# A block of eight batches on one core: the first norm's batch, the order of SyncE's transfers, and the prologue

## The chip, the cores and the metric

The kernel runs on one core of a Trainium2 chip. The time is device microseconds of one execution. A core has five engines with a queue each: PE multiplies matrices, DVE (VectorE) and ACT (ScalarE) work on SBUF and on PE's accumulator banks, POOL (GpSimd) works on SBUF, and SP (SyncE) only issues transfers. Each queue runs its instructions in order, and a wait on a semaphore holds up everything behind it in that queue.

## The reference

`x` is 8 batches of 1024 rows of 256 floats. The block computes

```python
x = x + attention(layernorm(x))        # 16 heads of 16, causal, rotary on q and k, out @ Wo.T
x = x + int8_ffn(layernorm(x), rhs)    # rows scaled by their absmax/127, rounded, @ rounded rhs, scaled back
```

The rotary step takes pairs of channels: `r1 = x1*cos - x2*sin`, `r2 = x1*sin + x2*cos`. The attention is `softmax(q k^T / 4)` over the keys at or before the query, times `v`.

## The kernel before, in words

**Batches and slots.** Batches run one after the other. A batch has 4 groups of 4 heads. A group is 12 slots (`COMBOS`, one slot for a block of up to 512 queries and 128 keys), so a batch has 48 slots, numbered 0 to 47; group g starts at slot 12g. In each slot PE computes the scores of the next slot's four heads (L541) into a ring of three banks, ACT takes the exponential (`probs`, L706), POOL masks the slots on the diagonal (L1135: slots 0 to 3, 5, 7, 9 and 11 of each group), and PE adds the values of the slot before (L559).

**Maxima.** The softmax subtracts the exact maximum of each row, which is found before the group's scores are computed. PE computes the scores a first time in 39 fills of three banks (L574, L577), DVE takes the maximum of each (L841), and `negate_max` (L848 to L854) turns them into rows that PE transposes (L607), ACT copies (L741) and a transfer places in the operand (`max_rows`). The fills of group g+2 begin in slot 7 of group g (`AHEAD`), 16 of the 39 fall there and 23 in slots 0 to 6 of group g+1.

**Side work.** Tables written by hand place the rest in the slots. `SIDE` is PE's, each element using one accumulator bank, `side_bank`, that must be emptied before the next element: `xt` (transpose the normalised input of the next batch, 4), `qk` (projections, 4 for heads 0 to 7, half 0, and 4 for half 1), `v` (4), `mx` (the maxima), and for the batch before `wo`, `tq`, `ff` (output projection, quantised rows and the second matmul). ACT empties `xt`, `qk`, `v`, `mx` at the end of the next slot, DVE the others. `VECTOR_SIDE`, `SCALAR_SIDE` and `POOL_SIDE` say in which slot, behind which fill or exponential, DVE, ACT and POOL do theirs: `stats`, `aggr`, `shift` (L864 to L882) and `norm` (L752) are the first norm of the next batch; `sums` inverts the softmax's sums (L888), `scale` multiplies them in (L892); `add`, `row_*`, `shift_rows`, `amax`, `finish` are of the batch before, as are ACT's `rows` (L762), `scaled` (L769) and `quant`.

**Rotary.** A half has four pieces (q and k, two column halves), and a piece seven POOL operations of 128x512 (`rope`, L1110), of which the last five split the result into three bf16 parts. Each piece needs its channels swapped by a transfer (`swap_pairs`, L373). `ROPE_AT` spreads the 28 operations of a half over the slots: half 0 of the next batch in slots 14 to 25, half 1 in 30 to 46. The parts are stored to DRAM (`store_parts`, L380), and `load_stack` (L399) loads them as the operands of a group: six transfers, 1.5 MB. A group's operand can be loaded once its scores of the batch before are done.

**SyncE's order** is written out in `run` under `block.sync`. A body b begins with `load_x(b+1)`, `load_stack(b, 2)`, `load_stack(b, 3)`, then `move_out(b-1, 3)` (L410, L412: the last group's output and sums), `load_residual`, `spread_recips` (L418 to L425: inverted sums to DRAM and back, broadcast). DVE's `sums` for the last half of batch b-1 stands in slot 5 of batch b.

**Ends.** The first body has no work of a batch before it (`tail` false), the last none of a next (`ahead` false). A prologue does the norm, projections and rotary of batch 0, the 39 fills of its group 0 and the first 16 (`EARLY`) of group 1, and after the last body an end does the output side of batch 7.

## Time and profile before

| | us |
|---|---|
| median of 3 runs (lowest, highest) | 1491.71 (1486.98, 1499.35) |
| profiled execution | 1491.35, span 1489.6 |
| PE busy in the span | 1265.1 (85%) |
| DVE, ACT, POOL busy | 977.9, 889.0, 798.3 |
| PE's mean granted clock | 0.938 of full speed |

Busy time is the union of an engine's instructions. The span is what one execution took on the engines; the time adds what lies around it. PE's clock has two levels, and the granted share says how the stretch was divided between them.

### The profile page before, as it was taken

The numbers are of one execution on the slowest core, as the hardware profiler recorded it, in microseconds if no ns is written. First come the engines' busy times: TensorE is split into PE (matmuls) and PEld (weight loads), VectorE is DVE, ScalarE is ACT, GpSimd is POOL, SyncE is SP. The second block draws the span as 40 slices with busy tenths as digits, with TensorE's granted clock in tenths as the row PEclk, the third lists the DMA queues.
The fourth block names the chain that finished last, engine by engine and source line by source line (L and its number), as shares of the span: only waits on it lengthen the run. The fifth ranks groups of instructions, "written<-read, shape, count | busy, mean of one in ns | idle before, by whom it ended". The sixth has DMA issues, their size and how long they took to land.

```text
span 1489.6 us, 23300 instructions
## 1 busy us (share of the span) xinstructions
PE 1265.1 (85%) x8032; PEld 544.5 (37%) x8064; DVE 977.9 (66%) x1951; ACT 889.0 (60%) x1985; POOL 798.3 (54%) x822
## 2 busy tenths in 40 slices
PE   4478989798997989798997989988997989979844
PEld 2223334243442434243342434333442434424212
DVE  4087656668775686767776777767676677757514
ACT  2107656566775576565766666655765666746743
POOL 3782758247661858338581668528681476611212
PEclk9759999899998999999999999999998999989986
DMA  4355162812754164711736145621727127440130
GB/s 134 88 113 97 51 135 70 175 33 61 150 121 97 51 117 110 168 30 55 158 96 138 50 82 135 144 65 47 151 72 175 33 62 151 95 93 1 49 69 29
DMA packets 82404, 139.67 MB, mean 94 GB/s; under 512 B 11120, under 2 KB 63600, under 8 KB 76144
## 3 DMA queue, kind: packets, MB, share of 16 engines
q1 hardware_dynamic: 79216, 137.66, 40.5%
q8 instruction: 65, 1.06, 0.3%
q10 hardware_dynamic: 3072, 0.53, 0.2%
q14 instruction: 51, 0.42, 0.1%
HBM read 77.86 MB, written 34.08 MB: 75 GB/s over the span
## 4 chain that ended last, share of the span: by engine, by line
PE 45%; DVE 15%; ACT 13%; DMA 12%; POOL 7%; SPq 4%; issue 3%; ACTq 1%; POOLq 0%; DVEq 0%
PE o_bank L559 11%; PE scores L541 10%; DVE maxima L841 8%; PE max_bank L577 8%; DMA sums<-o_raw 7%; ACT probs L706 7%; PE side_bank L596 5%; PE side_bank L611 4%; SPq L399 4%; POOL parts L1110 3%; PE side_bank L601 3%; DMA k_scratch<-parts 2%; DMA stack_k<-k_scratch 2%; PE max_bank L574 2%; ACT xn L769 2%
## 5 line engine op out<-in xcount | busy, mean ns | idle before, releaser
L841 DVE TENSOR_REDUCE maxima<-max_bank 128x1 f32<-128x512 f32 (+4 forms) x1248 | 757.6, 642 | 353.6 <-PE max_bank L577 345.9
L706 ACT ACTIVATE probs<-scores 128x512 f32<-128x512 f32 (+3 forms) x1536 | 694.4, 495 | 366.0 <-PE scores L541 345.3
L541 PE MATMUL scores<-stack_q,stack_k 98*128 98x512 bf16 (+3 forms) x1536 | 502.2, 334 | 36.2 <-ACT probs L706 31.0
L577 PE MATMUL max_bank<-stack_k,stack_q 96*128 96x512 bf16 (+3 forms) x1536 | 464.0, 339 | 19.9 <-DVE maxima L841 16.2
L1135 POOL TENSOR_SCALAR_AFFINE_SELECT probs<-probs 128x512 f32<-128x512 f32 x256 | 163.4, 638 | 529.5 <-ACT probs L706 529.2
L559 PE MATMUL o_bank<-probs,v_unit 128*32 128x512 f32 (+3 forms) x3072 | 335.8, 510 | 6.3 <-ACT o_raw L716 4.1
L541 PEld LDWEIGHTS scores<-stack_q,stack_k 98*128 98x128 bf16 x1536 | 148.6, 98 | 338.3 <-ACT probs L706 228.0
L574 PE MATMUL max_bank<-mask,ident_b 128*128 128x128 bf16 (+1 forms) x704 | 171.0, 243 | 80.5 <-DVE maxima L841 66.3
L577 PEld LDWEIGHTS max_bank<-stack_k,stack_q 96*128 96x128 bf16 x1536 | 151.4, 100 | 157.7 <-DVE maxima L841 79.3
L574 PEld LDWEIGHTS max_bank<-mask,ident_b 128*128 128x128 bf16 x736 | 73.0, 99 | 150.1 <-DVE maxima L841 109.7
L559 PEld LDWEIGHTS o_bank<-probs,v_unit 128*32 128x32 f32 x3072 | 61.1, 108 | 132.9 <-ACT probs L706 67.2
L611 PE MATMUL side_bank<-wo,attn 128*128 128x256 f32 x256 | 73.0, 414 | 19.6 <-DVE attn L892 17.2
L1110 POOL TENSOR_TENSOR raw_q<-raw_q,cos_t 128x512 f32<-128x512 f32 x32 | 40.6, 1269 | 76.9 <-DMA swapped<-raw_q 69.3
L1110 POOL TENSOR_TENSOR swapped<-swapped,sin_t 128x512 f32<-128x512 f32 x64 | 81.3, 1271 | 0.0
L596 PE MATMUL side_bank<-xnT,wk 128*128 128x512 f32 x128 | 68.1, 619 | 14.2 <-ACT raw_k L731 12.8
L1110 POOL TENSOR_TENSOR parts<-rotated,parts 128x512 bf16<-128x512 f32 x64 | 74.1, 1158 | 0.0
L752 ACT ACTIVATE xt<-xt,shift,rstd 128x256 f32<-128x256 f32 x64 | 38.2, 607 | 58.0 <-DVE shift L882 57.8
L596 PE MATMUL side_bank<-xnT,wq 128*128 128x512 f32 x128 | 66.6, 607 | 2.7 <-ACT raw_q L731 1.4
L601 PE MATMUL side_bank<-wv,xnT 128*128 128x256 f32 x256 | 66.2, 383 | 2.7 <-ACT v_all L737 2.1
L611 PEld LDWEIGHTS side_bank<-wo,attn 128*128 128x128 f32 x256 | 51.6, 207 | 33.1 <-DVE attn L892 17.5
L888 DVE RECIPROCAL sums<-sums 64x128 f32<-64x128 f32 x16 | 15.1, 941 | 71.9 <-DMA sums<-o_raw 71.9
L762 ACT ACTIVATE xn<-res,shift,rstd 128x256 f32<-128x256 f32 x64 | 38.7, 610 | 28.7 <-DVE shift L925 28.5
(75 smaller groups left out, 1112.4 us busy)
## 6 DMA issues: line engine op xcount, KB each, us to landing
q_scratch<-parts SPq DMA_DIRECT2D x32, 384.0 KB, 2.6
k_scratch<-parts SPq DMA_DIRECT2D x32, 384.0 KB, 2.5
stack_q<-q_scratch SPq DMA_DIRECT2D x32, 384.0 KB, 6.3
stack_k<-k_scratch SPq DMA_DIRECT2D x32, 384.0 KB, 8.8
xt<-x SPq DMA_DIRECT2D x8, 1024.0 KB, 6.6
...
```

The source lines that it names most:

```text
L399: sp.dma_start(stack[z][g][row:row + DK * times, :, :], src).then_inc(stack_loaded[g], 16)
L541: nc.tensor.matmul(scores[step % RING][:, 0:w], stack[1][g][0:STACK + 2, i, P * kb:P * (kb + 1)], stack[0][g][0:STACK + 2, i, q0:q0 + w], ...
L559: last = nc.tensor.matmul(o_bank[32 * i:32 * (i + 1), q0 - BANK * c:q0 - BANK * c + w], v_unit[g % 2][:, kb, i, :], probs[ci % PROB_TILES] ...
L574: nc.tensor.matmul(bank[:, :, kw - P:kw], ident_b[:, :], mask[:, 0:heads, :], start=True, stop=False, skip_group_check=True)
L577: last = nc.tensor.matmul(bank[:, i, :], stack[0][g][0:STACK, h0 + i, P * qb:P * (qb + 1)], stack[1][g][0:STACK, h0 + i, k0:k0 + kw], star ...
L596: last = nc.tensor.matmul(side_bank[:, :], (wq, wk)[z][:, k, P * h:P * (h + 1)], xnT[:, k, BANK * c:BANK * (c + 1)], start=(k == 0), stop= ...
L601: last = nc.tensor.matmul(half[:, s, :], xnT[:, k, P * (2 * n + s):P * (2 * n + s + 1)], wv[:, k, :], start=(k == 0), stop=(k == KH - 1))
L611: last = nc.tensor.matmul(half[:, s, :], attn[:, k, P * (2 * n + s):P * (2 * n + s + 1)], wo[:, k, :], start=(k == 0), stop=(k == KH - 1))
L706: nc.scalar.activation(probs[ci % PROB_TILES][:, i, 0:w], scores[step % RING][:, 0:w], ACT.Exp, scale=float(DK) ** -0.5).then_inc(exp_done, 1)
L841: nc.vector.tensor_reduce(maxima[:, part, qb, h0:h0 + heads], bank, AX.X, ALU.max)\
L1110: nc.gpsimd.tensor_tensor(*args).then_inc(rope_step, 1)
L1135: nc.gpsimd.affine_select(out=block_, in_=block_, compare_op=ALU.is_ge, fill=zero, base=0, pattern=[[0, GH], [1, P]], channel_multiplier=-1)\
```

## The change

The first norm now works two batches ahead. In body b, DVE's `stats`, `aggr`, `shift` (slots 36 to 42), POOL's `power` (41) and ACT's `norm` (44 to 47) are those of batch b+2, and `xt` of batch b+1 stands in slots 0 to 3; `body.second` is true where batch b+2 exists. `load_x(b+2)` is issued behind `xt` 3. The projections, half 0's rotary operations (slots 6 to 22) and several elements of the output side move with it.

On SyncE, body b begins with `load_stack(b, 2)` and `move_out(b-1, 3)`; `load_stack(b, 3)`, `spread_recips` and the residual follow, with swaps between them. `move_out(b, 0)` goes behind `load_stack(b+1, 0)`.

In the prologue, `o_bank` serves as a second side bank (odd elements); the 28 operations of half 0 are done by DVE (`rope_first`, same seven operations and waits), half 1 stays on POOL; `stack_k` of group 0 is issued on ACT's queue; DVE and ACT also do the norm of batch 1; and PE turns group 0's maxima ahead of the 16 fills. `load_half` issues the three transfers of one operand on a given queue. The increments of a semaphore named `passed`, which nothing waits for, are removed from all queues.

```diff
 SIDE = {
-    7: ("mx", 0), 8: ("xt", 0), 9: ("xt", 1), 10: ("xt", 2), 11: ("xt", 3),
-    12: ("qk", 0), 13: ("qk", 1), 14: ("qk", 2), 15: ("wo", 0), 16: ("qk", 3), 18: ("wo", 1), 19: ("mx", 0),
-    21: ("wo", 2), 24: ("wo", 3), 25: ("tq", 0), 27: ("qk", 4), 28: ("ff", 0), 29: ("qk", 5), 30: ("tq", 1),
-    31: ("mx", 0), 32: ("qk", 6), 33: ("qk", 7), 34: ("ff", 1), 35: ("tq", 2), 36: ("v", 0), 37: ("ff", 2),
-    38: ("v", 1), 39: ("tq", 3), 40: ("v", 2), 41: ("ff", 3), 42: ("v", 3), 43: ("mx", 0),
+    0: ("xt", 0), 1: ("xt", 1), 2: ("xt", 2), 3: ("xt", 3), 4: ("qk", 0), 7: ("mx", 0), 8: ("qk", 1),
+    10: ("qk", 2), 12: ("qk", 3), 16: ("wo", 0), 19: ("mx", 0), 20: ("wo", 1), 22: ("wo", 2), 24: ("wo", 3),
+    26: ("tq", 0), 28: ("qk", 4), 29: ("ff", 0), 30: ("tq", 1), 31: ("mx", 0), 32: ("qk", 5), 33: ("ff", 1),
+    34: ("qk", 6), 35: ("tq", 2), 36: ("qk", 7), 37: ("ff", 2), 38: ("v", 0), 39: ("tq", 3), 40: ("v", 1),
...
 VECTOR_SIDE = {
-    2: [(0, "stats", 0), (1, "stats", 1), (2, "stats", 2), (2, "stats", 3)],
-    3: [(0, "stats", 4), (0, "stats", 5), (1, "stats", 6), (1, "stats", 7)],
-    4: [(0, "aggr", 0), (1, "aggr", 1)], 5: [(0, "sums", 1)], 6: [(0, "shift", 0)], 11: [(0, "scale", 1)],
-    15: [(LAST_SLOT, "add", 0)],
-    16: [(0, "row_stats", 0), (1, "row_stats", 1), (2, "row_aggr", 0)],
-    18: [(3, "add", 1)],
-    19: [(0, "shift_rows", 0), (0, "row_stats", 2), (1, "row_stats", 3), (2, "row_aggr", 1)],
-    21: [(LAST_SLOT, "add", 2)],
-    22: [(0, "shift_rows", 1), (1, "row_stats", 4), (2, "row_stats", 5), (3, "amax", 0), (4, "row_scale", 0)],
-    23: [(0, "row_aggr", 2)], 24: [(3, "add", 3)],
-    25: [(0, "row_stats", 6), (1, "row_stats", 7), (LAST_SLOT, "quantT", 0)],
-    26: [(0, "amax", 1), (1, "row_scale", 1), (2, "shift_rows", 2), (2, "row_aggr", 3)],
-    28: [(0, "shift_rows", 3), (3, "finish", 0)], 31: [(0, "sums", 0)],
-    30: [(0, "amax", 2), (1, "row_scale", 2), (3, "quantT", 1)],
-    34: [(0, "amax", 3), (1, "row_scale", 3), (3, "finish", 1)],
-    35: [(LAST_SLOT, "quantT", 2)], 37: [(LAST_SLOT, "finish", 2)],
-    39: [(LAST_SLOT, "quantT", 3)], 41: [(LAST_SLOT, "finish", 3)], 45: [(0, "scale", 0)],
+    5: [(0, "sums", 1)], 11: [(0, "scale", 1)], 16: [(3, "add", 0)],
+    17: [(0, "row_stats", 0), (1, "row_stats", 1), (2, "row_aggr", 0)],
+    20: [(0, "shift_rows", 0), (3, "add", 1)],
+    21: [(0, "row_stats", 2), (1, "row_stats", 3), (1, "row_aggr", 1)],
+    22: [(3, "add", 2)], 23: [(0, "amax", 0), (1, "row_scale", 0)],
+    24: [(0, "shift_rows", 1), (1, "row_stats", 4), (2, "row_stats", 5), (3, "add", 3)],
+    25: [(0, "row_aggr", 2), (1, "row_stats", 6), (2, "row_stats", 7)],
+    26: [(0, "row_aggr", 3), (LAST_SLOT, "quantT", 0)], 27: [(0, "amax", 1), (1, "row_scale", 1)],
+    28: [(0, "shift_rows", 2), (1, "shift_rows", 3)], 29: [(LAST_SLOT, "finish", 0)], 30: [(3, "quantT", 1)],
+    31: [(0, "amax", 2), (1, "row_scale", 2)], 33: [(0, "sums", 0), (LAST_SLOT, "finish", 1)],
+    35: [(0, "amax", 3), (1, "row_scale", 3), (LAST_SLOT, "quantT", 2)],
+    36: [(0, "stats", 0), (1, "stats", 1), (2, "stats", 2), (3, "stats", 3)], 37: [(LAST_SLOT, "finish", 2)],
+    38: [(0, "stats", 4), (1, "stats", 5), (2, "stats", 6), (2, "stats", 7)], 39: [(LAST_SLOT, "quantT", 3)],
+    40: [(0, "aggr", 0), (1, "aggr", 1)], 41: [(LAST_SLOT, "finish", 3)], 42: [(0, "shift", 0)],
+    45: [(0, "scale", 0)],
 }
 VECTOR_SIDE = {at(t): x for t, x in VECTOR_SIDE.items()}
 SCALAR_SIDE = {
-    7: [(1, "norm", 0), (2, "norm", 1)], 8: [(1, "norm", 2), (2, "norm", 3)], 9: [(1, "norm", 4), (2, "norm", 5)],
-    10: [(1, "norm", 6), (2, "norm", 7)],
+    44: [(1, "norm", 0), (2, "norm", 1)], 45: [(1, "norm", 2), (2, "norm", 3)], 46: [(1, "norm", 4), (2, "norm", 5)],
+    47: [(1, "norm", 6), (2, "norm", 7)],
 }
 for j_ in range(4):
-    SCALAR_SIDE[21 + 4 * j_] = [(1, "rows", 2 * j_), (2, "rows", 2 * j_ + 1)]
-    SCALAR_SIDE[24 + 4 * j_] = [(0, "scaled", 2 * j_), (1, "scaled", 2 * j_ + 1), (2, "quant", j_)]
+    SCALAR_SIDE[22 + 4 * j_] = [(1, "rows", 2 * j_), (2, "rows", 2 * j_ + 1)]
+    SCALAR_SIDE[25 + 4 * j_] = [(0, "scaled", 2 * j_), (1, "scaled", 2 * j_ + 1), (2, "quant", j_)]
 SCALAR_SIDE = {at(t): x for t, x in SCALAR_SIDE.items()}
-POOL_SIDE = {5: [("power", 0)], 18: [("power2", 0)], 21: [("power2", 1)], 25: [("power2", 2)], 27: [("power2", 3)],
-             30: [("join", 0)], 36: [("join", 1)], 39: [("join", 2)], 43: [("join", 3)]}
+POOL_SIDE = {19: [("power2", 0)], 23: [("power2", 1)], 27: [("power2", 2), ("power2", 3)], 31: [("join", 0)],
+             35: [("join", 1)], 39: [("join", 2)], 41: [("power", 0)], 43: [("join", 3)]}
 POOL_SIDE = {at(t): x for t, x in POOL_SIDE.items()}
 ROPE_OPS = 7
 ROPE_HALF = 4 * ROPE_OPS
-ROPE_AT = {(0, 1): [0, 0, 2, 2, 2, 3, 2, 3, 2, 3, 2, 3], (0, 2): [2, 2] + [0] * (NC - 2),
...
+        def block_bank(use):
+            return o_bank if use < len(PROLOGUE) and use % 2 else side_bank
...
+                for z in range(2):
+                    if (n, g, z) != (0, 0, 1):
+                        load_half(sp, n, g, z)
...
-                if body.ahead and body.tail:
-
-                    load_x(b + 1)
                 if body.tail:
                     load_stack(b, 2)
-                    load_stack(b, 3)
                     move_out(b - 1, 3)
-                    load_residual(b - 1)
-                    spread_recips(b - 1, 1)
                 if body.ahead:
                     swap_pairs(b + 1, 0, 0, 0, body.emptied("qk", 0))
+                if body.tail:
+                    spread_recips(b - 1, 1)
+                    load_stack(b, 3)
+                if body.ahead:
                     swap_pairs(b + 1, 0, 0, 1, body.emptied("qk", 1))
                     store_parts(b + 1, 0, 0, 0)
                     swap_pairs(b + 1, 0, 1, 0, body.emptied("qk", 2))
+                if body.tail:
+                    load_residual(b - 1)
+                if body.second:
+                    sp.wait_ge(side_ready, body.used("xt", 3) + 1)
+                    load_x(b + 2)
+                if body.ahead:
                     store_parts(b + 1, 0, 0, 1)
                     swap_pairs(b + 1, 0, 1, 1, body.emptied("qk", 3))
                     store_parts(b + 1, 0, 1, 0)
-                move_out(b, 0, body if body.tail else None)
-                if body.ahead:
                     store_parts(b + 1, 0, 1, 1)
                     load_stack(b + 1, 0)
+                move_out(b, 0, body if body.tail else None)
                 move_out(b, 1)
                 if body.ahead:
                     swap_pairs(b + 1, 1, 0, 0, body.emptied("qk", 4))
-                if body.ahead:
-                    swap_pairs(b + 1, 1, 0, 1, body.emptied("qk", 5))
                     load_stack(b + 1, 1)
                 if body.tail:
                     store_out(b - 1, 0)
                 if body.ahead:
+                    swap_pairs(b + 1, 1, 0, 1, body.emptied("qk", 5))
+                spread_recips(b, 0)
+                if body.ahead:
                     store_parts(b + 1, 1, 0, 0)
                     swap_pairs(b + 1, 1, 1, 0, body.emptied("qk", 6))
-                spread_recips(b, 0)
...
-                    pe.wait_ge(side_free, use)
-                half = side_bank[:, :].rearrange("p (s n) -> p s n", s=2)
+                free = use if use >= len(PROLOGUE) else use - 1
+                if positive(free) and 0 in parts:
+                    pe.wait_ge(side_free, free)
+                bank = block_bank(use)
...
             for f in range(NF):
                 max_scores(0, 0, f)
+            side_wait("mx", 0, 0, 0)
+            side("mx", 0, len(PROLOGUE))
             for f in range(EARLY):
                 max_scores(0, 1, f)
-            side_wait("mx", 0, 0, 0)
-            side("mx", 0, len(PROLOGUE))
...
-                if kind == "norm" and body.ahead:
-                    normalise(body.b + 1, n)
+                if kind == "norm" and body.second:
+                    normalise(body.b + 2, n)
...
             for use, (kind, n) in enumerate(PROLOGUE):
+                if (kind, n) == ("qk", 6):
+                    for c in range(CHUNKS):
+                        act.wait_ge(parts_stored[c], 32)
+                    load_half(act, 0, 0, 1)
                 empty(kind, n, use, 0, 0)
             empty("mx", 0, len(PROLOGUE), 0, 0)
+            for s in range(SB):
+                normalise(1, s)
...
+            def rope_first(k):
...
+                    dve.wait_ge(pairs_swapped[c], 32 * (z + 1))
+                    if k == 0:
+                        dve.wait_ge(tables_loaded, 32)
+                    args = (r, r, cos_t[:, cols], ALU.mult)
+                elif op == 1:
...
+                nc.vector.tensor_tensor(*args).then_inc(rope_step, 1)
...
+            for k in range(ROPE_HALF):
+                rope_first(k)
+            for s in range(SB):
+                statistics(1, s)
+            aggregate(1, 0)
+            aggregate(1, 1)
...
             for f in range(EARLY):
                 take_max(0, 1, f)
+            negate_mean(1)
             run(FIRST)
...
-                        if g == GROUPS - 1 and ci == 8 and body.ahead:
-                            lay_out_values(b + 1, 0, body.emptied("v", 3))
...
+                if body.ahead:
+                    lay_out_values(b + 1, 0, body.emptied("v", 3))
...
-            for h in range(2):
-                for k in range(ROPE_HALF):
-                    rope(0, h, k)
-                if h == 0:
-                    pool.wait_ge(presets_ready, PRESETS)
-                    lay_out_values(0, 0, PROLOGUE.index(("v", 3)) + 1)
+            pool.wait_ge(presets_ready, PRESETS)
+            lay_out_values(0, 0, PROLOGUE.index(("v", 3)) + 1)
+            power(1)
+            pool.wait_ge(rope_step, ROPE_HALF)
+            for k in range(ROPE_HALF):
```

## Rows read from the trace of the kernel before

**Rows 1.** The page's chain of work that ended last, by engine and line

```profile
PE o_bank L559 11%; PE scores L541 10%; DVE maxima L841 8%; PE max_bank L577 8%; DMA sums<-o_raw 7%; ACT probs L706 7%; PE side_bank L596 5%; PE side_bank L611 4%; SPq L399 4%; POOL parts L1110 3%; PE side_bank L601 3%; DMA k_scratch<-parts 2%; DMA stack_k<-k_scratch 2%; PE max_bank L574 2%; ACT xn L769 2%
```

**Rows 2.** Busy time by stretch: batches 0 and 2; then clock, DMA share, GB/s

```profile
114.20:264.40 150.20, 141.71 (x923) 59.12 (x926) 99.00 (x185) 100.76 (x227) 91.68 (x93) 0.97 0.42 89
...
435.20:606.10 170.90, 152.88 (x1005) 66.81 (x1008) 121.39 (x243) 110.76 (x248) 99.30 (x101) 0.97 0.44 100
```

**Rows 3.** DVE's waits from batch 1 to batch 7 (us, times, longest)

```profile
DVE sums L888 <- DMA sums<-o_raw: 56.0, 7, 11.3
```

**Rows 4.** Busy time in slot 7 of batches 0 and 2

```profile
131.80:134.70 2.90, 2.90 (x23) 1.19 (x22) 2.64 (x6) 2.75 (x7) 0.00 (x0) 1.00 0.99 164
452.80:465.90 13.10, 5.25 (x23) 1.41 (x21) 5.35 (x11) 2.77 (x6) 0.64 (x1) 0.61 0.74 170
```

**Rows 5.** SyncE's issues in batch 2, which starts at 435.2: start, us

```profile
436.49 1.85 SPq L399 DMA_DIRECT2D stack_q<-q_scratch  x3
...
444.78 0.59 SPq L412 DMA_DIRECT2D sums<-o_raw  x1
...
485.59 4.82 SPq L373 DMA_DIRECT2D swapped<-raw_q  x4
```

**Rows 6.** Timeline of DVE where the sums are inverted in batch 2

```profile
459.53 0.94 DVE L888 RECIPROCAL sums<-sums 64x128 f32<-64x128 f32 x1 [8.07 <-DMA sums<-o_raw]
```

**Rows 7.** Busy time of a stretch ahead of that wait, in batch 2

```profile
441.30:451.40 10.10, 8.98 (x64) 2.80 (x56) 9.78 (x29) 7.19 (x17) 4.02 (x5) 1.00 1.01 180
```

**Rows 8.** Timeline of the prologue up to the first fill

```profile
12.20 4.04 ACT L752 ACTIVATE xt<-xt,shift,rstd 128x256 f32<-128x256 f32 x8 [10.13 <-DVE shift L882]
...
22.36 3.46 PE L596 MATMUL side_bank<-xnT,wq 128*128 128x512 f32 x4 [0.69 <-ACT xnT L723]
...
26.56 3.77 SPq L373 DMA_DIRECT2D swapped<-raw_q  x4
...
29.59 1.27 POOL L1110 TENSOR_TENSOR raw_q<-raw_q,cos_t 128x512 f32<-128x512 f32 x1 [11.04 <-DMA swapped<-raw_q]
...
63.92 0.65 POOL L1127 COPY v_unit<-v_all 128x512 f32<-128x512 f32 x1
...
66.67 1.90 SPq L399 DMA_DIRECT2D stack_q<-q_scratch  x3
...
78.58 0.40 PE L574 MATMUL max_bank<-mask,ident_b 128*128 128x256 bf16 x1 [10.08 <-DMA stack_k<-k_scratch]
```

**Rows 9.** Groups of DVE's operations: count, busy us, mean ns

```profile
L864 DVE BATCH_NORM_STATS2 stats<-xt 128x6 f32<-128x256 f32 x64 | 24.1, 413 | 6.5 <-DMA xt<-x 6.5
...
L892 DVE TENSOR_TENSOR attn<-attn,recips 128x1024 f32<-128x1024 f32 x16 | 21.1, 1316 | 10.2 <-DMA recips<-rec_scratch 10.2
...
L1030 DVE TENSOR_TENSOR rhs_f<-rhs_f,ff_out 128x256 f32<-128x256 f32 x2 | 0.8, 422 | 0.0
```

**Rows 10.** Busy time while group 0's operands load in the prologue

```profile
70.60:74.60 4.00, 0.00 (x0) 0.00 (x0) 0.00 (x0) 0.00 (x0) 0.00 (x0) 0.50 1.01 166
```

**Rows 11.** Timeline from the first maxima of group 1 to the first exponentials

```profile
103.26 8.67 DVE L841 TENSOR_REDUCE maxima<-max_bank 128x2 f32<-128x256 f32 x16
...
114.23 2.45 ACT L706 ACTIVATE probs<-scores 128x512 f32<-128x512 f32 x5 [3.28 <-PE scores L541]
```

**Rows 12.** Timeline of ACT in slot 24 of batch 2

```profile
526.66 0.60 ACT L769 ACTIVATE xn<-xn,magic,row_inv 128x256 f32<-128x256 f32 x1 [2.75 <-DVE row_inv L941]
```

**Rows 13.** The same small DVE operation in the prologue and in batch 7

```profile
102.03 1.19 DVE L854 TENSOR_TENSOR neg_max_parts<-neg_max,neg_max_parts 128x32 bf16<-128x32 f32 x1
...
1322.05 0.19 DVE L854 TENSOR_TENSOR neg_max_parts<-neg_max,neg_max_parts 128x32 bf16<-128x32 f32 x1
```

**Rows 14.** DMA issues from 434 to 446: size and us to landing

```profile
xt<-x SPq DMA_DIRECT2D x1, 1024.0 KB, 6.8
res<-x SPq DMA_DIRECT2D x1, 1024.0 KB, 16.7
```

**Rows 15.** Instructions on `res` in batch 2: durations, first and last start

```profile
L902 DVE TENSOR_TENSOR res<-side_bank,res x4: 680/686/692, 496.3 to 533.2; 128x512 f32<-128x512 f32 x4
```

More of the change, by code:

```diff
@@ L961, in side @@
                 b = body.b
-                if kind == "stats" and body.ahead:
-                    statistics(b + 1, n)
-                elif kind == "aggr" and body.ahead:
-                    aggregate(b + 1, n)
-                elif kind == "shift" and body.ahead:
-                    negate_mean(b + 1)
+                if kind == "stats" and body.second:
+                    statistics(b + 2, n)
+                elif kind == "aggr" and body.second:
+                    aggregate(b + 2, n)
+                elif kind == "shift" and body.second:
+                    negate_mean(b + 2)
                 elif kind == "sums" and (n == 0 or body.tail):
```

77 lines of the change are left out of this document (45 added, 32 removed), and 1 row of the table SIDE.

## The prediction

> **What bounds the kernel now.** The chain of waits comes first. It gives PE's three attention lines and DVE's maxima their expected shares, and then two entries that belong to no engine's work: 7% for the transfer of the sums and 4% for SyncE issuing operand loads [rows 1]. The reader should ask where a transfer of 16 KB can hold up everything. The stretches of the batches come second. Batch 2 has PE busy for 152.88 of 170.90 us, batch 0 for 141.71 of 150.20 [rows 2]: PE is close to the bound inside a batch, but 18 us in each middle batch are its idle time. DVE's waits say where: seven waits for the sums, one in each of batches 1 to 7, 56.0 us in all [rows 3]. The slot in which they fall is 7. Slot 7 takes 2.90 us in batch 0, which has no sums of a batch before it, and 13.10 us in batch 2, at 0.61 of the clock instead of 1.00 [rows 4].
>
> SyncE's queue tells why. In batch 2 the loads of two operands (four groups of three issues, 3 MB) go out from 436.49 on, and the sums only at 444.78 [rows 5]. DVE stands at the reciprocal until 459.53 [rows 6]. In between the DMA engines are full: share 1.00 at 180 GB/s [rows 7]. With 3 MB and `load_x`'s 1 MB ahead of it, the small transfer lands some 15 us after its issue. DVE's stopped queue holds the maxima, PE's fills wait for them, and PE's scores stand behind the fills. One late transfer stops every engine and costs PE its clock too.
>
> The prologue is a serial chain. The first swap lands at 29.59, POOL's 28 rotary operations end at 63.92, the loads are issued from 66.67, the first fill is at 78.58 [rows 8], the first exponential at 114.23 [rows 11].
>
> **Term 1, the sums.** After the change only `load_stack(b, 2)` is ahead of `move_out(b-1, 3)`. Three issues take 1.85 us [rows 5], so the six start at 436.5 and end at 440.3, and the sums go out near 441.6. Ahead of them in the DMA engines lie 1.5 MB; at 180 GB/s [rows 7] that is 8.5 us, so they land near 447 to 448. DVE asked for them 8.07 us before 459.53, at 451.5 [rows 6], and will ask later, since 4 `xt` and a `qk` now stand ahead of slot 5. The wait goes, with 4 us or more to spare. Each costs its wait and the restart at half clock: in batch 2, 13.10 less 2.90 is 10.2 us for a wait of 8.07, so 2.1 us on top. Seven waits: 56.0 + 7 x 2.1 = **70.7 us**. Bounds: 56 if the restart is really PE's work that must be done anyway, 75 if the longest wait (11.3) carries more.
>
> What is late next: `load_stack(b, 3)` now stands behind the swap that waits for `qk` 0 (ACT, end of slot 5) and behind the inverted sums. It is needed in slot 7 of group 1, so it has over 20 us. `recips` goes out ahead of it, so `scale` in slot 11 finds it.
>
> **Term 2, half 0 of batch 0 on DVE.** Two banks let PE transpose while ACT empties: ACT's norms end at 16.2, and PE's four `xt` need two pairs with one hand-over between, so the first projection starts near 19.0 instead of 22.36, 3.3 us earlier [rows 8], and the first swap lands at 26.3. DVE does 256 columns in 0.422 and 1024 in 1.316 us [rows 9]; on the line between them 512 columns are 0.72, and since some of the longer ones ran beside POOL I take 0.70. 28 x 0.70 = 19.6 us against POOL's 34.3 (29.6 to 63.9). The other swaps hide behind the piece before. Rotary ends at 45.9 instead of 63.9: **-18.0** with the banks. Bounds for one operation: 0.66 (half of 1.316) and 0.84 (two of 0.422), or -19.1 to -14.1. DVE's added statistics (8 x 0.41, 3.3 us [rows 9]) and the rounding of `rhs` fit into the 13 us while the store and the loads are under way.
>
> Issuing `stack_k` on ACT saves one round of issues, 1.90 us [rows 8]. But in that stretch the DMA share is already 1.01 at 166 GB/s [rows 10], and 1.5 MB at that rate are 9.5 of the 11.9 us between issue and first fill. I take **-1.0**, between 0 and -1.9. The Trainium skill (DMA: Bandwidth & Descriptors, Issuing engines are not separate DMA queues) says that transfers from several engines interleave on the same 16 and save only sequencer time. The trace agrees on the full engines; by the rule the gain is the issue time at most.
>
> First fill: 78.6 - 19.0 = 59.6.
>
> **Term 3, from there to the first exponential.** Now 35.7 us (78.58 to 114.23). DVE's last maximum ends at 103.26 + 8.67 = 111.9, so DVE is done 33.4 us after the first fill [rows 11]. That stays. New: PE turns the maxima first, so the banks of group 1 aren't filled ahead while DVE negates, +0.8; and behind the 16 maxima come `negate_mean(1)`, 0.2, and ACT's eight norms of batch 1, 4.04 us [rows 8], ahead of its first exponential. The operand's rows are in place long before, but ACT is not free: 33.4 + 0.8 + 0.2 + 4.0 + 0.2 = 38.6, **+2.9**. The early turning buys nothing. First exponential at 59.6 + 38.6 = 98.2 instead of 114.2: **-16.0** for the prologue. POOL's half 1 starts once its swaps have landed, near 59, and ends 34 us later, at 93; its group 2 operand is needed in slot 7, 20 us after 98. Hidden; if it slipped by 10 us it would show.
>
> **Term 4, the moved side work.** The same elements are spread otherwise, so PE's work per batch stays. Two small effects. ACT in slot 24 waits 2.75 us for DVE's `row_inv` [rows 12]; `rows`, `amax` and `scaled` now stand a slot apart more, which should save about 1 us in each of six batches: -6, bounds 0 and -16. Against it, POOL's rotary operations now run in slots 6 to 11 of group 0, where POOL was nearly free. `neg_max_parts` takes 1.19 us beside them and 0.19 alone [rows 13], and `scale` at most one POOL operation, 1.27. Perhaps 0.5 us per batch: +3.5, bounds 0 and +9. The Trainium skill (SBUF — State Buffer, Who interferes with whom) says that a VectorE instruction with two SBUF inputs contends with a GpSimd one that reads SBUF. The two rows agree; taken at its full price of one POOL operation for both in each batch, term 4 would be positive by some 11 us. **-2.5** in all. The four statistics in slots 36 and 38 lie beside PE work. If that cover is gone, 3.3 us per batch. The increments of `passed`: nothing.
>
> **Batch 0** had no bubble and keeps its 150.2. The end is the same code.
>
> **The sum,** against the profiled execution: 1491.35 - 70.7 - 16.0 - 2.5 = **1402 us**. That execution lies 0.4 us below the median of the runs shown, so nothing is corrected.
>
> **Rivals.**
>
> *B, the queue moves the wait on.* `load_residual` now stands behind the swap that waits for `qk` 2, emptied at the end of slot 11. In batch 2 the first swap went out at 485.59, 40 us after the start of the batch less the bubble; the new place is about the same, 40. The first `add` was at 496.3 [rows 15], 51 us in by that count, and stands one slot later: 53. Its 1 MB landed after 16.7 us behind full engines, `load_x`'s after 6.8 [rows 14]. At 6.8 it hides by 6 us. At 16.7 DVE waits 4 us, seven times, plus some clock: +30 to 35, **1435**. For: `load_x` is issued right behind and the rotary swaps are around it. Against: no operand load stands ahead of it any more. A POOL late by 3 us with a mask behind a swap has the same price.
>
> *C, more idle goes.* Outside slot 7 a middle batch has about 10 us of idle PE (18.0 less 7.9). If the wider spacing takes half, -5 x 6: **1372**.
>
> *D, the sums stay late in part.* POOL ends half 1 later, `load_stack(b, 2)` starts later, and the sums behind it miss slot 5 by some us: half of term 1 stays, **1437**.
>
> *E, slower.* The place is B's: DVE at `add` 0. To eat the 89 us, the residual would have to be 14 us late in each of 7 batches (89/7 = 13, clock included), that is, land 27 us after its issue, 10 us above the longest shown. From there on the time is above 1491; at 30 us, **1505**.
>
> *F, the bubble was cover.* The bound is PE's work and DVE's, and the 10 us are given back later in the batch because the rotary or the operand loads of the next groups come no sooner. Batch 0, with the full rotary of batch 1 and no bubble, speaks against: 150.2 us, and the output side's three matmul kinds don't add the rest. **1480**.
>
> **Chances.** Forecast 0.62, B 0.15, C 0.11, D 0.06, E 0.03, F 0.03. Faster by over 1% (1% is about what a measurement of this kernel tells from no change): 0.95; within 1%: 0.02; slower: 0.03. The range takes in the bounds of terms 1, 2 and 4, and reaches towards B and C: **1376 to 1434**.
>
> **What would show it.** In the changed profile DVE's wait for the sums is gone but for the end's, slot 7 takes about 3 us, the batches about 161, and the clock share is above 0.96. DVE's rotary operations take near 0.70, the first fill is near 60 and the first exponential near 98, with ACT's norms of batch 1 right ahead of it. A wait of DVE for `res` means B. A middle batch above 165 means that term 1 was wrong; a first exponential after 105, term 2.

## The result, and the profile after

The changed kernel takes 1350.58 us (median, 1344.33 to 1351.52) against 1495.53 for the kernel before in the same runs: a ratio of 0.9026, 95% interval 0.898 to 0.9073. The forecast was 1402, range 1376 to 1434. The sign was right, but the time is 25 us below the range. The profiled execution took 1344.33 us, its span is 1342.2; it is the shortest of these runs, so the rows below add up to some 6 us less than the median.

The page's chain of the changed kernel by engine and line, to be read against [rows 1] (the rotary and the projection lines have moved by a few numbers):

```profile
PE 61%; DVE 15%; ACT 10%; DMA 7%; POOL 4%; issue 2%; ACTq 0%; SPq 0%; POOLq 0%; DVEq 0%
PE o_bank L561 16%; PE scores L543 14%; PE max_bank L579 12%; DVE maxima L852 8%; ACT probs L710 6%; PE side_bank L600 5%; PE side_bank L615 5%; PE side_bank L605 4%; DMA swapped<-raw_q 3%; PE max_bank L576 2%; DMA stack_q<-max_rows 2%; PE side_bank L595 1%; ACT o_raw L720 1%; ACT xt L757 1%; DVE neg_max_parts L865 1%
```

The 7% for the transfer of the sums and SyncE's 4% have gone from the list. PE has 61% of the chain.

Busy time by stretch of the changed kernel, columns as in [rows 2 and 4]: batch 0, batch 2, batch 7, slot 7 of batch 2, and slots 24 and 25 of batch 2.

```profile
99.50:240.50 141.00, 137.16 (x922) 59.34 (x927) 101.77 (x186) 99.71 (x229) 91.58 (x93) 0.98 0.48 101
395.20:547.80 152.60, 148.10 (x1006) 67.19 (x1009) 124.85 (x243) 109.40 (x249) 100.21 (x101) 1.00 0.51 113
1155.90:1287.30 131.40, 118.40 (x831) 46.23 (x831) 82.68 (x169) 95.31 (x223) 29.74 (x44) 0.97 0.27 56
414.70:417.60 2.90, 2.90 (x23) 1.15 (x21) 2.60 (x5) 1.80 (x4) 2.90 (x4) 1.00 0.20 49
469.00:475.30 6.30, 6.24 (x43) 3.21 (x42) 6.09 (x14) 5.39 (x12) 0.96 (x2) 1.00 0.99 169
```

The budget, span against span, with the forecast beside it:

| stretch | before | after | change | forecast |
|---|---|---|---|---|
| to the first exponential | 114.2 | 99.5 | -14.7 | -16.0 |
| batch 0 | 150.2 | 141.0 | -9.2 | 0 |
| batches 1 to 6 | 1027.0 | 915.4 | -111.6 | -73 with batch 7 |
| batch 7 | 142.5 | 131.4 | -11.1 | |
| end | 55.7 | 54.9 | -0.8 | 0 |

Slot 7 is at 2.90 us as forecast; "the bubble" below is its 10.2 us of stop in a middle batch. What was not forecast is in batch 0, which never had the bubble, and in the other slots of the middle batches. Slots 24 and 25 took 9.80 us in batch 2 before and take 6.30 now. Slots 8 to 23 took 57.4 and take 51.4; 19 of their matmuls moved ahead of slot 7, which made slots 0 to 6 longer by only 1.9. These are slots 8 to 23 and 24 and 25 of the kernel before, the latter in batch 3 too, then slots 8 to 23 of the changed one:

```profile
465.90:523.30 57.40, 53.52 (x350) 24.45 (x349) 39.16 (x71) 36.79 (x84) 33.93 (x35) 1.00 0.14 39
523.30:533.10 9.80, 6.94 (x42) 3.16 (x44) 7.40 (x16) 6.25 (x13) 6.07 (x7) 1.00 0.08 29
694.10:705.60 11.50, 8.65 (x42) 4.04 (x44) 7.42 (x16) 6.36 (x13) 7.76 (x9) 0.85 0.07 24
...
417.60:469.00 51.40, 49.20 (x331) 21.98 (x331) 39.62 (x73) 31.22 (x73) 39.72 (x39) 1.00 0.52 129
```

In the whole of batch 2, PE's idle time falls from 18.0 to 4.5 us (152.60 less 148.10), of which the bubble explains 7.9. PE's busy time falls too, from 152.88 to 148.10, with the same matmuls. Of these 4.8 us, 2.35 are in slot 7, where the clock was at 0.61. The other 2.4 come out of stretches with a granted clock of 1.00 in both kernels, and no row explains them. In batch 3 the clock fell outside the bubble too: the same 42 matmuls of slots 24 and 25 took 8.65 us of busy time at 0.85, and 6.94 in batch 2 at 1.00.

The prologue's timeline of the changed kernel, DVE's first rotary operation, the end of the rotary part, both queues' loads and the first fill:

```profile
22.40 0.60 ACT L736 ACTIVATE raw_q<-side_bank 128x512 f32<-128x512 f32 x1 [3.02 <-PE side_bank L600]
...
25.98 0.69 DVE L924 TENSOR_TENSOR raw_q<-raw_q,cos_t 128x512 f32<-128x512 f32 x1 [2.96 <-DMA swapped<-raw_q]
...
35.33 1.03 POOL L1172 COPY v_unit<-v_all 128x512 f32<-128x512 f32 x1 [16.60 <-ACT v_all L742]
...
35.76 1.14 DVE L924 TENSOR_TENSOR swapped<-swapped,sin_t 128x512 f32<-128x512 f32 x1
...
44.78 2.70 DVE L875 BATCH_NORM_STATS2 stats<-xt 128x6 f32<-128x256 f32 x8
...
47.63 2.18 ACTq L366 DMA_DIRECT2D stack_k<-k_scratch  x3
...
60.24 0.40 PE L576 MATMUL max_bank<-mask,ident_b 128*128 128x256 bf16 x1 [18.83 <-DMA stack_k<-k_scratch]
```

DVE's 28 operations run from 25.98 to 44.78, 0.67 us each (forecast 0.70), and the first fill is at 60.24 (forecast 59.6).

### The profile page after: what moved, and what is told of

Same layout as the page of the kernel before. It is cut to its first block, busy times and chain, and to the rows that moved or that the text cites. A ratio compares the mean times of both kernels' runs of the same rounds, so it can differ in the third digit from the quotient of the medians.

```text
span 1342.2 us, 22802 instructions
## 1 busy us (share of the span) xinstructions
PE 1218.2 (91%) x8032; PEld 546.5 (41%) x8064; DVE 1016.8 (76%) x1979; ACT 878.9 (65%) x1985; POOL 768.6 (57%) x794
## 4 chain that ended last, share of the span: by engine, by line
PE 61%; DVE 15%; ACT 10%; DMA 7%; POOL 4%; issue 2%; ACTq 0%; SPq 0%; POOLq 0%; DVEq 0%
PE o_bank L561 16%; PE scores L543 14%; PE max_bank L579 12%; DVE maxima L852 8%; ACT probs L710 6%; PE side_bank L600 5%; PE side_bank L615 5%; PE side_bank L605 4%; DMA swapped<-raw_q 3%; PE max_bank L576 2%; DMA stack_q<-max_rows 2%; PE side_bank L595 1%; ACT o_raw L720 1%; ACT xt L757 1%; DVE neg_max_parts L865 1%
## 5 line engine op out<-in xcount | busy, mean ns | idle before, releaser
L710 ACT ACTIVATE probs<-scores 128x512 f32<-128x512 f32 (+3 forms) x1536 | 681.6, 495 | 304.5 <-PE scores L543 298.9
L543 PE MATMUL scores<-stack_q,stack_k 98*128 98x512 bf16 (+3 forms) x1536 | 491.4, 330 | 25.4 <-ACT probs L710 16.2
L579 PE MATMUL max_bank<-stack_k,stack_q 96*128 96x512 bf16 (+3 forms) x1536 | 458.1, 334 | 4.5 <-DVE maxima L852 1.9
L561 PE MATMUL o_bank<-probs,v_unit 128*32 128x512 f32 (+3 forms) x3072 | 329.1, 501 | 15.6 <-ACT o_raw L720 9.1
L576 PE MATMUL max_bank<-mask,ident_b 128*128 128x128 bf16 (+1 forms) x704 | 168.5, 239 | 20.3 <-DMA stack_k<-k_scratch 18.8
L1157 POOL TENSOR_TENSOR parts<-rotated,parts 128x512 bf16<-128x512 f32 x60 | 69.4, 1156 | 0.0
L600 PE MATMUL side_bank<-xnT,wq 128*128 128x512 f32 x120 | 62.9, 608 | 0.0
L605 PE MATMUL side_bank<-wv,xnT 128*128 128x256 f32 x240 | 62.8, 385 | 0.0
L600 PE MATMUL side_bank<-xnT,wk 128*128 128x512 f32 x120 | 62.7, 606 | 0.1
L615 PEld LDWEIGHTS side_bank<-wo,attn 128*128 128x128 f32 x256 | 47.8, 198 | 30.1 <-DVE attn L933 17.3
L1163 POOL TENSOR_TENSOR res<-res,ff_out 128x512 f32<-128x512 f32 x32 | 40.5, 1267 | 16.8 <-DVE ff_out L994 16.8
```

Source lines behind the costliest of these rows:

```text
L543: nc.tensor.matmul(scores[step % RING][:, 0:w], stack[1][g][0:STACK + 2, i, P * kb:P * (kb + 1)], stack[0][g][0:STACK + 2, i, q0:q0 + w], ...
L561: last = nc.tensor.matmul(o_bank[32 * i:32 * (i + 1), q0 - BANK * c:q0 - BANK * c + w], v_unit[g % 2][:, kb, i, :], probs[ci % PROB_TILES] ...
L576: nc.tensor.matmul(bank[:, :, kw - P:kw], ident_b[:, :], mask[:, 0:heads, :], start=True, stop=False, skip_group_check=True)
L579: last = nc.tensor.matmul(bank[:, i, :], stack[0][g][0:STACK, h0 + i, P * qb:P * (qb + 1)], stack[1][g][0:STACK, h0 + i, k0:k0 + kw], star ...
L600: last = nc.tensor.matmul(bank[:, :], (wq, wk)[z][:, k, P * h:P * (h + 1)], xnT[:, k, BANK * c:BANK * (c + 1)], start=(k == 0), stop=(k == ...
L605: last = nc.tensor.matmul(half[:, s, :], xnT[:, k, P * (2 * n + s):P * (2 * n + s + 1)], wv[:, k, :], start=(k == 0), stop=(k == KH - 1))
```

## The experiments

All are timed in rounds with the kernel before; a difference between two of them is taken from their medians. The kernel before had medians from 1493.28 to 1497.43 us in these rounds, so such a difference is good to some 4 us. Where a time is said against "the changed kernel" it is against 1350.58, if nothing else is said.

**1. The order of the sums alone.** In the kernel before:

```diff
                     load_stack(b, 2)
-                    load_stack(b, 3)
                     move_out(b - 1, 3)
+                    load_stack(b, 3)
                     load_residual(b - 1)
```

> The kernel before, with SyncE's load_stack(b, 3) moved behind move_out(b-1, 3), and nothing else. Theory T (the late sums were worth some 10 us in each of seven batches, and the rest of the gain of 145 us is 15 us of prologue and 60 us of other stalls in the slots): DVE's seven waits for the sums inside the batches fall from 56 us to under 10, batch 2 goes from 170.9 to about 161, the time to about 1425. Rival R (the late sums were nearly all of it, because the stop and the half clock behind it disturb the rest of the batch): a batch near 153 and a time near 1365.

Measured: 1434.11 us, ratio 0.9588 (0.9566 to 0.961), 63 us less than before. DVE's waits from batch 1 to 7, and batch 2:

```profile
DVE sums L888 <- DMA sums<-o_raw: 5.2, 7, 1.0
```

```profile
428.00:589.50 161.50, 152.88 (x1009) 67.09 (x1008) 119.80 (x243) 110.81 (x248) 99.36 (x101) 0.99 0.47 106
```

Theory T holds, the rival falls. 56.0 us of waits became 5.2, and the batch is 161.5 long, where the forecast for the whole change had 161. So term 1 was right for this cause. The changed kernel's 152.6 are another 9 us less, and these are not the sums.

**2. The row chain spaced as well.** On top of 1:

```diff
-    SCALAR_SIDE[21 + 4 * j_] = [(1, "rows", 2 * j_), (2, "rows", 2 * j_ + 1)]
-    SCALAR_SIDE[24 + 4 * j_] = [(0, "scaled", 2 * j_), ...
+    SCALAR_SIDE[22 + 4 * j_] = [(1, "rows", 2 * j_), (2, "rows", 2 * j_ + 1)]
+    SCALAR_SIDE[25 + 4 * j_] = [(0, "scaled", 2 * j_), ...
```

with DVE's `amax` and `row_scale` in slots 23, 27, 31, 35, and `tq` 0 and its `quantT` in 26.

> The first kernel of this study (sums ahead of stack 3) and, on top, the row chain of the batch before spaced as in the changed kernel: ACT's rows in slots 22, 26, 30, 34 and scaled in 25, 29, 33, 37, DVE's amax and row_scale in 23, 27, 31, 35, tq 0 in slot 26. Prologue, first norm and rotary stay as before. Theory T: the stretch of slot 24 (6.4 us in batch 2 before, 2.35 after the change) loses about 4 us in each of seven batches, so 25 us less than the first kernel, near 1400. Rival (the chain's wait in slot 24 is only hidden by it, PE's work stands there anyway): within 5 us of the first kernel.

Measured: 1409.46 us, ratio 0.9417 (0.9381 to 0.9453), 25 us less than kernel 1, as expected. Moving a few small operations by a slot is worth ten times what I had booked for all moved side work. Batches 0 and 2 of this kernel, then slots 24 and 25 of batch 2 in kernel 1 and in this one:

```profile
114.60:267.40 152.80, 143.19 (x927) 59.70 (x926) 98.94 (x185) 100.76 (x227) 91.61 (x93) 0.96 0.42 88
423.90:580.60 156.70, 150.02 (x1010) 66.67 (x1008) 120.62 (x243) 110.38 (x249) 99.26 (x101) 1.00 0.48 110
...
507.90:516.80 8.90, 7.01 (x43) 3.16 (x44) 6.53 (x16) 6.24 (x13) 6.34 (x7) 1.00 0.01 2
501.70:509.00 7.30, 6.67 (x45) 3.25 (x45) 7.23 (x16) 5.63 (x12) 6.37 (x7) 1.00 0.11 38
```

and ACT's waits for `row_inv` from batch 1 to 7 in the kernel before, in kernel 1 and in this one:

```profile
ACT xn L769 <- DVE row_inv L941: 18.8, 14, 2.8
ACT xn L769 <- DVE row_inv L941: 15.8, 14, 2.7
ACT xn L770 <- DVE row_inv L942: 10.1, 16, 1.9
```

The time came as expected, but not where. Batch 2 is 4.8 us shorter, and slots 24 and 25 give only 1.6 of it; the rest is spread over the batch. And ACT's own waits for `row_inv` fell by 5.7 us in all against kernel 1, a quarter of the gain. So the run shows what the spacing is worth, not by which wait.

**3. The same chain tightened in the changed kernel.**

```diff
-    22: [(3, "add", 2)], 23: [(0, "amax", 0), (1, "row_scale", 0)],
-    24: [..., (2, "row_stats", 5), (3, "add", 3)],
+    22: [(3, "add", 2)],
+    24: [..., (2, "row_stats", 5), (3, "amax", 0), (3, "row_scale", 0), (3, "add", 3)],
```

and likewise `amax` and `row_scale` 1, 2, 3 in slots 28, 32, 36.

> The changed kernel with DVE's amax and row_scale moved one slot later, behind the maxima and right ahead of the slot in which ACT needs them (24, 28, 32, 36 instead of 23, 27, 31, 35). Theory T (what slot 24 lost before was the latency of this chain): ACT waits for row_inv by 1 to 3 us again at slot 25, 29, 33 or 37, +14 to +40 us over seven batches, time 1365 to 1390. Rival (the order within DVE's queue does not matter, PE is the bound): within 5 us of 1351.

Measured: 1458.6 us, ratio 0.9758 (0.9725 to 0.9792): 108 us more than the changed kernel, far above the expected 14 to 40. ACT's waits from batch 1 to 7 of this kernel, then of the changed one:

```profile
ACT xn L774 <- DVE row_inv L981: 93.2, 26, 4.6
```

```profile
ACT xn L774 <- DVE row_inv L981: 5.1, 16, 0.5
```

The mechanism is the expected one, at three times the size. Nearly all four elements of each of the seven batches wait (26 waits of 3.6 us), where one per batch was expected. While ACT stands at `scaled`, its exponentials stand behind, and PE's scores wait for their banks. PE's waits in the whole of this kernel, then of the changed one:

```profile
PE scores L543 <- ACT probs L710: 70.9, 85, 5.5
PE scores L543 <- ACT probs L710: 16.2, 33, 6.3
```

DVE's maxima then wait for the fills and hold its next small operation. ACT's added waits are 88 us of the 108, so here a wait is paid in full and a little more.

**4. Four megabytes ahead of the sums again,** in the changed kernel: `load_stack(b, 3)` and `load_residual(b - 1)` moved ahead of `move_out(b - 1, 3)`.

> The changed kernel with load_stack(b, 3) and load_residual(b-1) put ahead of the sums again, so that 4 MB lie ahead of them instead of 1.5 MB. Theory T (bytes ahead in the DMA engines set when the sums land, 180 GB/s): they land some 24 us after the first load's issue, DVE asks about 18.5 us after it, so a wait of 5 to 6 us and 2 us of half clock in each of seven batches, +50 to +60 us, time 1400 to 1411. Rival (it was SyncE's own order of issues that mattered, a few us): +0 to +15.

Measured: 1397.3 us, ratio 0.934 (0.9309 to 0.937), 47 us more. DVE waits:

```profile
DVE sums L928 <- DMA sums<-o_raw: 55.2, 7, 8.5
```

Theory T holds: the waits are those of before, the cost is a little under the 50 to 60.

**5. Three megabytes ahead of them:** `load_stack(b, 3)` alone moved ahead.

> The changed kernel with load_stack(b, 3) alone ahead of the sums again; no 1 MB load is ahead of them, so 3 MB. Theory T by bytes: sums land 18 us after the first issue at 393.85 in batch 2, near 412.5, just when DVE asks (412.5). So 0 to 2 us per batch, 0 to 14 in all, time 1350 to 1364: taking load_x away alone would have cured most of the stop. Rival: the operand load alone brings back half of the 47 us that 4 MB cost, 1370 or more.

Measured: 1370.78 us, ratio 0.9192 (0.9163 to 0.9221), 20 us more.

```profile
DVE sums L929 <- DMA sums<-o_raw: 30.7, 7, 5.1
```

SyncE's first operand load of batch 2 in this kernel, and DVE's reciprocal, which starts when the sums have landed:

```profile
396.64 1.85 SPq L366 DMA_DIRECT2D stack_q<-q_scratch  x3
...
418.96 0.94 DVE L929 RECIPROCAL sums<-sums 64x128 f32<-64x128 f32 x1 [3.57 <-DMA sums<-o_raw]
```

The byte count expected at most 2 us per batch; 4.4 came, and theory T's time is missed. The rival's is met: the operand load alone brings back near half of what 4 MB cost. The order by bytes holds (1.5 MB: 0, 3 MB: 30.7, 4 MB: 55.2 us of waits). But in batch 2 the sums landed 22.3 us after the first issue, where 180 GB/s had given 18. The 0.25 MB of `attn`, which `move_out` sends ahead of the sums, were not in the count; by that rate they are 1.4 us of the 4.3.

**6. The first half's rotary operations on POOL,** in the changed kernel.

```diff
-            for k in range(ROPE_HALF):
-                rope_first(k)
...
+            for k in range(ROPE_HALF):
+                rope(0, 0, k)
             pool.wait_ge(presets_ready, PRESETS)
```

> The changed kernel with half 0 of batch 0 on POOL again, the two banks, ACT's share of the loads and the rest of the prologue as changed. Theory T: POOL's 28 operations of 1.23 instead of DVE's of 0.67 us are 15.5 us more ahead of the first fill, near 76; the time goes up by 15 to 16, to about 1366. Rival (DMA or presets bound the prologue): under 8 us.

Measured: 1365.32 us, ratio 0.9157 (0.9122 to 0.9192), 15 more. Its first fill is at 77.33:

```profile
77.33 0.39 PE L576 MATMUL max_bank<-mask,ident_b 128*128 128x256 bf16 x1 [24.87 <-DMA stack_k<-k_scratch]
```

17.1 us later than 60.24, and the first exponential, at 116.6, is later by the same. Theory T holds. POOL's first rotary operation is this one, 2.2 us ahead of the kernel before's [rows 8]:

```profile
27.43 1.26 POOL L1155 TENSOR_TENSOR raw_q<-raw_q,cos_t 128x512 f32<-128x512 f32 x1 [8.34 <-DMA swapped<-raw_q]
```

Of these 2.2 us, 1.3 reach the first fill (77.33 for 78.58): so much are the banks and the second queue worth without DVE's part.

**7. Half 0's operations where they were,** in the changed kernel.

```diff
-ROPE_AT = {(0, 0): [0] * 6 + [2, 2, 2, 1, 2, 2], (0, 1): [2, 1, 2, 2, 2, 1, 2, 2, 1, 1, 1, 0],
+ROPE_AT = {(0, 1): [0, 0, 2, 2, 2, 3, 2, 3, 2, 3, 2, 3], (0, 2): [2, 2] + [0] * (NC - 2),
```

> The changed kernel with half 0's rotary operations where they were before, in slots 14 to 25 instead of 6 to 22; norm, projections and all else as changed. What is left between the second kernel of this study (1409) and the changed one, prologue aside, is 12 us in batch 0 and about 5 in each middle batch. Theory P (the rotary operations end too late: a mask waits behind them and group 0's operand for slot 31 is loaded late): batch 0 goes from 141 to about 150, the middle batches up by 3 to 5, time 1375 to 1390. Rival (it is the first norm's DVE and ACT work in slots 0 to 10 that cost it): within 8 us of 1350.

Measured: 1484.01 us, ratio 0.9943 (0.9915 to 0.997). Theory P and the rival both missed, by about 100 us. Two new waits, DVE's for the residual, of which the changed kernel has none, and PE's for `o_raw`, of which it has 9.1 us:

```profile
DVE res L943 <- DMA res<-x: 60.1, 6, 10.5
```

```profile
PE o_bank L561 <- ACT o_raw L720: 54.7, 26, 11.0
```

These are rival B's place: SyncE's queue stands at a store that waits for rotary operations, and behind it are the residual's load and, later, `move_out(b, 0)`. The edit had pulled two things apart that the change moves together, so it did not measure the operations' place.

**8. The same, with SyncE's queue freed.** On top of 7:

```diff
-                    store_parts(b + 1, 0, 0, 0)
-                    swap_pairs(b + 1, 0, 1, 0, body.emptied("qk", 2))
                 if body.tail:
                     load_residual(b - 1)
...
                     load_x(b + 2)
                 if body.ahead:
+                    store_parts(b + 1, 0, 0, 0)
+                    swap_pairs(b + 1, 0, 1, 0, body.emptied("qk", 2))
                     store_parts(b + 1, 0, 0, 1)
...
+                move_out(b, 0, body if body.tail else None)
+                if body.ahead:
                     store_parts(b + 1, 0, 1, 1)
                     load_stack(b + 1, 0)
-                move_out(b, 0, body if body.tail else None)
```

> The late-rotary kernel (half 0 in slots 14 to 25 in the changed kernel, 1484 us) stopped in two places: DVE's first add waited for the residual, whose load stood on SyncE behind a store of rotary output, and copying o_raw waited for move_out(b, 0) behind load_stack(b+1, 0). Here SyncE issues residual and load_x ahead of that store, and move_out(b, 0) ahead of the last store and load_stack(b+1, 0), as before the change. Theory S (SyncE's order behind the rotary operations was the cost, not the operations themselves): most of the 133 us go; what stays is the late operand for slot 31 and the mask in batch 0, 9 to 12 us there and 2 to 4 in each middle batch, time 1370 to 1385. Rival (late rotary operations cost by POOL and by ACT's projections waiting): still above 1420.

Measured: 1381.61 us, ratio 0.9248 (0.9216 to 0.9279), 102 us less than 7, and 31 more than the changed kernel beside it (kernel 12). Batches 0 and 2:

```profile
99.80:254.30 154.50, 140.30 (x921) 60.57 (x926) 101.46 (x186) 100.58 (x229) 91.50 (x93) 0.96 0.42 92
409.90:565.80 155.90, 148.17 (x1005) 67.05 (x1008) 123.18 (x243) 109.21 (x249) 98.94 (x101) 1.00 0.51 110
```

and PE's waits between 160 and 205 us, in the middle of batch 0:

```profile
PE o_bank L562 <- POOL probs L1180: 6.7, 5, 2.5
PE max_bank L577 <- DMA stack_k<-k_scratch: 3.6, 1, 3.6
```

Theory S holds. Late rotary operations hold up the masks that stand behind them on POOL, and the operand for slot 31 is loaded late. That costs 13.5 us in batch 0 and 3.3 in batch 2, against the changed kernel. The kernel before shows the same two waits in its batch 0 (1.8 us for the mask and 2.3 for `stack_k`), with the clock at half behind each.

**9. An increment of `passed` ahead of each mask,** in the changed kernel.

> The changed kernel with one of the removed increments put back, the most frequent one and nearest to PE's path: POOL's ahead of each of the 256 masks. Theory: an increment costs POOL's queue some 0.05 us and the mask has a slot's time; within 3 us of the changed kernel. Rival (the increments held the masks up): over 10 us slower.

Measured: 1349.52 us, ratio 0.9031 (0.9008 to 0.9055), against 1351.01. The theory holds: the masks' increments cost nothing that shows; those of the other queues weren't tried.

**10. Batch 1's norms off the path.** In the changed kernel `negate_mean(1)` goes ahead of the prologue's fills and

```diff
-            empty("mx", 0, len(PROLOGUE), 0, 0)
             for s in range(SB):
                 normalise(1, s)
+            empty("mx", 0, len(PROLOGUE), 0, 0)
```

> The changed kernel with negate_mean(1) ahead of the prologue's fills on DVE, and ACT's eight norms of batch 1 ahead of emptying the maxima. Theory T (as in term 3: these norms, 4.04 us, stand between the last maximum and the first exponential, and the early turned maxima gain nothing for that reason): the first exponential comes at 95 to 96 instead of 99.5, time 4 us less, near 1346. Rival (something else, the banks' hand-over or the transfer of the rows, ends last there): within 1 us.

Measured: 1341.09 us, ratio 0.9021 (0.8968 to 0.9074). ACT's timeline, this kernel:

```profile
52.28 4.04 ACT L757 ACTIVATE xt<-xt,shift,rstd 128x256 f32<-128x256 f32 x8 [1.17 <-DVE shift L892]
...
93.53 2.45 ACT L710 ACTIVATE probs<-scores 128x512 f32<-128x512 f32 x5 [8.11 <-PE scores L543]
```

and DVE's last maxima in this kernel:

```profile
86.64 7.97 DVE L852 TENSOR_REDUCE maxima<-max_bank 128x2 f32<-128x512 f32 x14 [0.21 <-PE max_bank L579]
```

DVE's and ACT's in the changed kernel:

```profile
94.35 1.12 DVE L892 SCALAR_TENSOR_TENSOR shift<-mean_var,rstd 128x8 f32<-128x8 f32 x1
```

```profile
95.51 4.04 ACT L757 ACTIVATE xt<-xt,shift,rstd 128x256 f32<-128x256 f32 x8 [10.27 <-DVE shift L892]
99.45 2.39 ACT L710 ACTIVATE probs<-scores 128x512 f32<-128x512 f32 x5
```

The norms did stand between the last maximum and the first exponential. The gain there is 5.9 us, not 4: DVE's small `shift`, beside POOL's rotary operations, took 1.12 us, where I had booked 0.2. And the first exponential now starts at 93.53, ahead of the end of DVE's last maxima (94.61), so that the early turned maxima count at last. By its own interval this kernel isn't told from the changed one; 11 does that.

**11 and 12. Both, and the changed kernel again,** five rounds each. Kernel 11 adds to 10:

```diff
-ROPE_AT = {(0, 0): [0] * 6 + [2, 2, 2, 1, 2, 2], (0, 1): [2, 1, 2, 2, 2, 1, 2, 2, 1, 1, 1, 0],
+ROPE_AT = {(0, 0): [0] * 6 + [2, 2, 2, 1, 0, 3], (0, 1): [3, 1, 2, 2, 2, 1, 2, 2, 1, 1, 1, 0],
```

> The changed kernel with batch 1's norms ahead of the maxima's emptying (as in the kernel that took the norms off the path, 1341) and slot 10's two rotary operations moved to slots 11 and 12, since POOL stands 7.6 us there at the swap ahead of the mask of slot 11. Expected by the theory that this wait delays the mask in some batches: 1 us less per batch than the norms' move alone, 1333 to 1340. Rival (PE waits there for the transfer of the maxima's rows, not for the mask): equal to it, 1341 to 1346.

> The changed kernel itself, as the yardstick on this chip: 1345 to 1352.

Measured: 1341.36 us, ratio 0.8982 (0.896 to 0.9004), and 1351.01, ratio 0.9044 (0.902 to 0.9068). Kernel 11 is faster than kernel 12, the changed one, by 9.7 us or 0.7%. About 6 of them are there at the first exponential; where the others come from is open. The moved rotary operations show no gain over kernel 10, which is what the rival said: the 7.6 us for which POOL stands at the swap look covered. Kernel 10's interval is too wide to exclude a gain of a few us.

## Why the prediction was wrong

**Term 1** (70.7, bounds 56 to 75) was right: experiment 1 gave 63. There 5.2 us of waits stayed, so 50.8 us of waits were worth 63, which makes the restart 1.8 us per stop instead of 2.1.

**Terms 2 and 3** were right in their large steps: first fill 60.24 against 59.6, first exponential 99.5 against 98.2. Experiment 6 gave 15 us for DVE's part by the time and 17 by the first fill. Experiment 10 showed that the early turning of the maxima gains nothing while ACT's norms stand behind the fills. Two small steps failed: `shift` took 1.12 us for 0.2, and the 1.0 us for `stack_k` on ACT's queue is not seen. It went out at 47.63 together with `stack_q`, and the first fill came 12.6 us behind; before it was 11.9 behind the first issue. The DMA engines were full, as this row shows (share 1.02 at 172 GB/s), and SyncE had issued half 1's swaps from 49.63 and group 1's operands from 52.16 beside it:

```profile
52.00:56.00 4.00, 0.00 (x0) 0.00 (x0) 0.06 (x1) 0.00 (x0) 0.00 (x0) 0.50 1.02 172
```

By the Trainium skill (DMA: Bandwidth & Descriptors, Issuing engines are not separate DMA queues) the gain would be the issue time at most. The trace agrees. No run puts `stack_k` back on SyncE.

**Term 4 failed, and "Batch 0 keeps its 150.2" with it.** I booked -2.5 us with bounds of -16 and +9 for all moved side work. It was near -67: 145 in all by the medians, less 63 and less 15. Its parts, as far as runs show them:

- *The row chain:* -25 (experiment 2). The prediction took one wait of 2.75 us [rows 12], saw that it would shrink, and wrote "about 1 us in each of six batches". The wait was read as its own price. But there were 14 such waits from batch 1 to 7, 18.8 us in all, not six. The stretch of slots 24 and 25 had 9.80 us with PE idle for 2.9, a number that the windows would have given. (Batch 0's 4.6 us there are no yardstick: without an output side it has 34 matmuls instead of 42.) And in experiment 2 the waits explain a quarter of the gain, so their own rows could not have given it. Experiment 3 shows how steep it is: four pairs of operations one slot later, +108 us.
- *The earlier rotary operations:* -31 at most (experiment 8). The prediction priced them for contention on DVE, +3.5, and asked what they would collide with; it never asked what they had been holding up. In batch 0 before, 8.5 us of the 150.20 were idle [rows 2], and I took batch 0 as the clean yardstick because it lacked the one wait that I was following. The 31 us are too much for their share, though. Kernel 8 has the changed kernel's other tables, and its batch 0 takes 154.5 us, where the kernel before had 150.2 and kernel 2, with the same work in it, 152.8. The change gained 9.2 in batch 0, not 13.5.
- *The rest,* about 13 us between kernel 2 and the changed one with the prologue and the rotary part taken off, and more if that part is smaller, is open. The projections and the first norm moved in that step, and no run separates them. The subtraction also assumes that the parts add up, which experiments 3 and 7 warn against.

**The contention price** was right in kind and too low on DVE. DVE's rotary operation at 35.76 took 1.14 us beside POOL's copy and its neighbours 0.69; the `shift` took 1.12. These are `neg_max_parts` and `shift` in the kernel before, then both and `scale` (`attn`, mean 1316 ns before [rows 9]) in the changed one:

```profile
L854 DVE TENSOR_TENSOR neg_max_parts<-neg_max,neg_max_parts 128x32 bf16<-128x32 f32 x32 | 15.6, 489 | 1.1
L882 DVE SCALAR_TENSOR_TENSOR shift<-mean_var,rstd 128x8 f32<-128x8 f32 x8 | 1.2, 152 | 1.1 <-POOL rstd L1072 1.1
...
L865 DVE TENSOR_TENSOR neg_max_parts<-neg_max,neg_max_parts 128x32 bf16<-128x32 f32 x32 | 24.4, 762 | 1.1
L933 DVE TENSOR_TENSOR attn<-attn,recips 128x1024 f32<-128x1024 f32 x16 | 24.4, 1523 | 10.0 <-DMA recips<-rec_scratch 10.0
L892 DVE SCALAR_TENSOR_TENSOR shift<-mean_var,rstd 128x8 f32<-128x8 f32 x8 | 6.5, 817 | 1.0 <-POOL rstd L1119 1.0
```

The three groups took 17.4 us more of DVE's time; the prediction had booked 3.5 us of time for `neg_max_parts` and `scale`. The Trainium skill (SBUF — State Buffer, Who interferes with whom) says that a VectorE instruction with two SBUF inputs contends with a GpSimd one that reads SBUF. The trace agrees for these three, which have two. How much of the 17.4 us reaches the time no run separates; term 4 as a whole came out near -67, and not at the +11 that the prediction had at the rule's full price.

**The rivals.** *C, more idle goes*, had the right direction: it took half of 10 us per batch and gave 1372. PE's idle in batch 2 did fall by 5.6 us beside the bubble. The other gap to 1351 is batch 0 (9.2 us) and PE's busy time outside slot 7, which fell by 2.4 us in batch 2. I had counted the clock only inside slot 7; batch 3's slots 24 and 25, at 0.85, show that it cost elsewhere too. *B* did not come in the changed kernel, DVE shows no wait for `res`, but experiment 7 shows that its place is real and what it costs. *F*, that the bubble was cover, is refuted by experiment 1.
